# A decoder layer on eight cores: cross heads moved to 32 adjacent rows, keys placed by DMAs, plain down products, and a written order of stages

## The edit

1. The down product of every turn is the plain float32 product; `whi`, `wlo`, `ghi` and `glo` are gone.
2. In the cross attention each head has its own 32 adjacent rows of queries and keys. One scores step of 448 columns over 128 rows becomes four matmuls of 112 columns over 32 rows. `HEADS` is gone: a query stack is one ScalarE copy in place of four DVE multiplications, and the maxima are added by one DVE operation in place of four ScalarE ones.
3. Twelve DMAs for each sequence write the keys to their rows; the `ks` products and their ScalarE copies are gone.
4. The projection is loaded by one DMA in place of eight and placed by four ScalarE copies; `kf` and `qf` work on halves of 64 rows. The causal scores work on 32 rows.
5. `timetable` is replaced by a written order for each engine; `UNITS` could hold an expert for both sequences, but with `ALONE = 8` it holds 16 turns as before.

```diff
-            sp.wait_ge(pool_set, 2)
-            proj = io["proj"].rearrange("(c r) d f -> r d c f", c=2)
-            for r in range(H // 2):
-                sp.dma_start(PD[HD * r:HD * (r + 1), :, F * r:F * (r + 1)], proj[r]).then_inc(pd_loaded, 16)
+            sp.dma_start(PDC, io["proj"].rearrange("(c r) d f -> (r d) c f", c=2)).then_inc(pd_loaded, 16)
...
+            def stack_keys(u):
+
+                sp.wait_ge(ones_set, u + 1)
+                for slot, part, done in ((0, KH, s.xk_hi), (2, KH, s.xk_hi), (1, KL, s.xk_lo)):
+                    sp.wait_ge(done, u + 1)
+                    for g in range(G):
+                        sp.dma_start(KS[u][slot:P:G, :, g, :].bitcast(F32), part[rows_of[g]].bitcast(F32)).then_inc(ks_loaded[u], 16)
+
+            stack_keys(0)
+            stack_keys(1)
             sp.wait_ge(s.h1_ps, 2)
             load_expert(0)
...
-            def gates():
-                for q in range(LAST_TURN):
-
-                    yield f"m{q}.wlo"
-                    pool.wait_ge(w_hi, q + 1)
-                    pool.tensor_tensor(WL[q % 2], SLOTS[SLOT[q]][1], WH[q % 2].bitcast(F32), ALU.subtract).then_inc(w_lo, 1)
...
-                for r in range(4):
-                    yield f"{AB[u]}.ks{r}_sb"
...
-                    act.activation(KS[u][:, c, g:g + 2, :], KB[u][:, :, 0:SE], ACT.Identity, bias=ONEROW[:, 0:1]
-                                   ).then_inc(ks_sb, 1)
...
-                            act.wait_ge(half.mT_ps, n + 1)
-                        ins = act.activation(QS[n % 2][maxrows, :, j, :], MB[u][2][maxrows, 0:G * S].rearrange("p (g q) -> p g q", g=G),
-                                             ACT.Copy, scale=HEADS[maxrows, j:j + 1])
-                    ins.then_inc(half.qm_sb, 1)
+                    yield f"{AB[u]}.stack{c}_sb"
+                    act.wait_ge(qs_ps, n + 1)
+                    act.activation(QS[n][:], MB[u][1 + c][:, 0:G * S].rearrange("p (g q) -> p g q", g=G), ACT.Copy).then_inc(qs_sb, 1)
...
-                    act.activation(WH[q % 2], SLOTS[SLOT[q]][1], ACT.Copy).then_inc(w_hi, 1)
...
-                        dve.tensor_tensor(qs[:, g], MB[u][g % 2][:, 0:S].unsqueeze(1).to_broadcast([P, G, S]),
-                                          HEADS[:].unsqueeze(2).to_broadcast([P, G, S]), ALU.mult).then_inc(qs_sb, 1)
...
+                    yield f"{AB[u]}.turned{c}"
+                    dve.wait_ge(half.mT_ps, n + 1)
+                    v = QS[n][:].rearrange("p g q -> p (g q)")
+                    dve.tensor_tensor(v, MB[u][2][:, 0:G * S], v.bitcast(F32), ALU.add).then_inc(half.qm_sb, 1)
...
-                        dve.tensor_tensor(GL[q % 2].rearrange("p f q -> p (f q)"), GU[q % 2][:],
-                                          GH[q % 2][:].rearrange("p f q -> p (f q)").bitcast(F32), ALU.subtract).then_inc(g_lo, 1)
...
-                    for t in range(2):
-                        g = 2 * (r % 2) + t
-                        rows = slice(Q * g, Q * g + Q)
-                        ins = product(KB[u][:, t, 0:SE], [(SK_HI[rows, :], KH[rows, r // 2, :]), (SK_LO[rows, :], KL[rows, r // 2, :])])
-                    ins.then_inc(ks_ps, 1)
...
-                    for g in range(G):
-                        ins = pe.transpose(MB[u][2][0:Q, g * S:(g + 1) * S], MHL[:, g * MAXROWS:g * MAXROWS + Q].bitcast(F32),
-                                           ident[0:S, 0:S])
+                    for h in range(H):
+                        g, j = divmod(h, G)
+                        ins = pe.matmul(MB[u][2][rows_of[j], g * S:(g + 1) * S], MHL[:, h, :].bitcast(F32), ident[0:S, 0:S], start=True, stop=True)
...
-                            pe.matmul(banks[k % len(banks)][0:KT, 0:G * S], KS[u][:, c, g, kc * KT:(kc + 1) * KT],
-                                      QS[n % 2][:, g].rearrange("p j q -> p (j q)"), start=True, stop=True).then_inc(st_ps, 1)
+                            for g in range(G):
+                                ins = pe.matmul(banks[k % len(banks)][0:KT, g * S:(g + 1) * S], KS[u][rows_of[j], c, g, kc * KT:(kc + 1) * KT],
+                                                QS[n][rows_of[j], g, :], start=True, stop=True)
+                            ins.then_inc(st_ps, 1)
...
-                    pe.matmul(PS[0:S, 2 * u + t % 2, 0:G * S], QPT[u][:, t, :], KPT[u][:], start=True, stop=True).then_inc(parts[u].cs_ps, 1)
+                    for i in range(GQ):
+                        ins = pe.matmul(PS[0:S, 2 * u + t % 2, i * S:(i + 1) * S], QPT[u][rows_of[t], i, :], KPT[u][rows_of[t], :], start=True,
+                                        stop=True)
+                    ins.then_inc(parts[u].cs_ps, 1)
...
-                            for g, w in ((GH, 0), (GH, 1), (GL, 0)):
-                                ins = pe.matmul(PS[0:S, q % 2, 0:D], g[q % 2][:, f, :], weights[w][:, f, :],
-                                                start=(f == 0 and g is GH and w == 0), stop=(f == EC - 1 and g is GL))
+                            ins = pe.matmul(PS[0:S, bank_of(q, unit.seqs[u]), 0:D], g[:, f, u, :], w2[:, chunk, :],
+                                            start=(chunk == 0), stop=(chunk == EC - 1))
```

More of the change, by code:

```diff
@@ L48, with loads, completes, bank_of @@
 EXPERT = DC * 2 * FE + EC * D
[L51 to L56, removed]
+Unit = namedtuple("Unit", "expert seqs chunks")
+ALONE = 8
+UNITS = [*[Unit(e, (0,), range(EC)) for e in range(ALONE)],
+         *[Unit(e, (0, 1), range(h * EC // 2, (h + 1) * EC // 2)) for e in range(ALONE, E) for h in range(2)],
+         *[Unit(e, (1,), range(EC)) for e in reversed(range(ALONE))]]
+N_UNITS = len(UNITS)
+VISITS = [e for k, e in enumerate(u.expert for u in UNITS) if not k or UNITS[k - 1].expert != e]
+LAST_UNIT = [q for q, u in enumerate(UNITS) if q + 1 == N_UNITS or UNITS[q + 1].expert != u.expert]
+N_SLOTS = 5
+def loads():
+    held, used, out, of = {}, {}, [], []
+    for v, e in enumerate(VISITS):
+        if e not in held:
+            k = len(held)
+            if k == N_SLOTS:
+                again = {x: next((w for w in range(v, len(VISITS)) if VISITS[w] == x), len(VISITS)) for x in held}
+                gone = max((x for x in held if used[x] < v - 1), key=lambda x: (again[x], -used[x]))
+                k = held.pop(gone)
+                out.append((k, e, used[gone]))
+            else:
+                out.append((k, e, None))
+            held[e] = k
+        used[e] = v
+        of.append((held[e], sum(k == held[e] for k, *_ in out)))
+    return out, of
+LOADS, VISIT_LOAD = loads()
+UNIT_LOAD = [VISIT_LOAD[next(v for v, last in enumerate(LAST_UNIT) if q <= last)] for q in range(N_UNITS)]
+def completes(q):
+    return EC - 1 in UNITS[q].chunks
+ADDS = [(q, u, 2 * ((unit.expert - ALONE) % 2) + u if len(unit.seqs) > 1 else q % 2)
+        for q, unit in enumerate(UNITS) if completes(q) for u in unit.seqs]
+def bank_of(q, u):
+    last = q if completes(q) else q + 1
+    return next(bank for p, v, bank in ADDS if (p, v) == (last, u))
+def added_before(q, bank):
+    return max([n + 1 for n, (p, _, b) in enumerate(ADDS) if b == bank and p < q], default=0)
+def sums_to(q, u):
+    return 1 + [(p, v) for p, v, _ in ADDS].index((q, u))
+FIRST_JOINT = ALONE
+LAST_OF = [max(q for q, u, _ in ADDS if u == v) for v in range(NB)]
 ROWS = ["b_out", "gamma", "beta", "b2", "bp", "ln1_w", "ln2_w"]
@@ L81 @@
 AB = "AB"
[L89 to L96, removed]
@@ L100 @@
[L100 to L124, removed]
@@ L128 @@
[L128 to L155, removed]
@@ L189, in softmax_stages @@
[L189 to L201, removed]
@@ L256 @@
-ARRIVES = {"A.xT": 3.0, "A.qk0": 5.8, "A.kf0": 6.5, "A.v": 8.8, "B.xT": 7.2, "A.ctxT0": 10.5, "A.xk0": 11.8, "A.xv0": 13.1, "A.x_bias": 15.5,
-           "A.wo": 17, "A.h0": 23, "A.xq0": 28, "B.ctxT0": 30, "lam0": 15.5, "init": 8.5}
-HOP, SETTLE = .25, .1
-SPARE = (("B.qf_sb", "A.values0.0"), ("A.pv1_sb", "B.values0.0"), ("B.pv1_sb", "m1.up0"))
-GAP, TURN_US = .35, .1
-PATIENCE = .05
-URGENT = {("rest_a", "A"): 200, ("maxima", "B"): 200, ("gates", "m"): -200}
-def timetable(**ways):
-    needs = {}
-    for way in ways.values():
-        last = {}
-        for k, (stage, engine, us, *follows) in enumerate(way):
-            of = {f: HOP for f in (*(follows or [s[0] for s in way[max(k - 1, 0):k]]), *AFTER.get(stage, []))}
-            needs[stage] = (engine, us, of)
-            for f in last.get(engine, []):
-                of.setdefault(f, 0)
-            last[engine] = [stage]
-    for stage, (_, _, of) in needs.items():
-        if stage.startswith("B.") and "A" + stage[1:] in needs:
-            of.setdefault("A" + stage[1:], 0)
-        for f in of:
-            if needs[f][0] == needs[stage][0]:
-                of[f] = min(of[f], 0 if needs[f][0] == "PE" else SETTLE)
-    urgent = {stage: URGENT.get((name, stage[0:1]), 0) for name, way in ways.items() for stage, *_ in way}
-    users = {stage: [] for stage in needs}
-    for stage, (_, _, of) in needs.items():
-        for f in of:
```

(216 more changed lines are left out.)

307 lines of the change are left out of this document (138 added, 169 removed).

## The program it belongs to

```python
x = LN(x + linear_attention_and_mlp(x))          # 16 heads of 16, 64 features for each head
x = LN(x + cross(x, ctx))
x = LN(x + ffn(x))                               # causal attention, then 8 experts

def cross(query, ctx):                           # 16 heads, two halves of 8 dimensions each
    a1 = softmax(q1 * SCALE @ k1.T) @ v          # 112 queries, 375 keys
    a2 = softmax(q2 * SCALE @ k2.T) @ v
    return rms(a1 - lam * a2) * subln_w * (1 - LAMBDA_INIT) @ Wp.T + bp

def experts(h):                                  # top 2 of 8 by weight, but every expert is computed
    for e in range(8):
        g = silu(h @ w1[e].T) * (h @ w3[e].T)    # 112 x 512 for each sequence
        out += (g @ w2[e].T) * wfull[:, e]
```

## The kernel as it stood

| | before |
|---|---|
| time, median of 3 | 258.04 us |
| profiled execution, span of the slowest core | 261.1 us |
| TensorE matmul busy | 235.9 us (90%) |
| weight loads busy | 193.6 us (74%) |
| VectorE busy | 160.0 us (61%) |
| ScalarE busy | 109.8 us (42%) |
| GpSimd busy | 80.2 us (31%) |
| DMA moved | 24.58 MB |
| share of the chain of work that ended last: PE / POOL / ACT / DVE | 62% / 10% / 9% / 7% |

### One profiled run, no edit

The page is one execution under the profiler, slowest core; times in us unless marked ns, Lnnn a source line. Parts: engine busy times, 40 slices in busy tenths (PEclk is TensorE's granted clock), DMA queues, the critical chain, the costliest instruction groups (busy, mean ns, idle before and its releaser), DMA issues.

```text
span 261.1 us, 4572 instructions; the slowest of 8 cores (250.5 to 261.1 us)
## 1 busy us (share of the span) xinstructions
PE 235.9 (90%) x1848; PEld 193.6 (74%) x1848; DVE 160.0 (61%) x314; ACT 109.8 (42%) x200; POOL 80.2 (31%) x107
## 2 busy tenths in 40 slices
PE   5996999999999979999998895998999989988992
PEld 3783779776886646687645694995989988888881
DVE  0315343423895955889882286888856987777742
ACT  1061345231136886326568721343544533333310
POOL 8404011113000120042232274652735346443301
PEclk9998589955999999999999998999999999999998
DMA  4699500000006930600000410444500002872000
GB/s 107 159 252 350 170 3 0 3 1 0 0 4 241 363 122 3 228 15 0 4 0 3 187 56 0 147 187 176 216 3 1 3 1 51 295 282 117 0 0 18
DMA packets 9276, 24.58 MB, mean 94 GB/s; under 512 B 1546, under 2 KB 5816, under 8 KB 7848
## 3 DMA queue, kind: packets, MB, share of 16 engines
q1 hardware_dynamic: 8876, 23.91, 26.8%
q10 hardware_dynamic: 380, 0.38, 0.4%
HBM read 24.07 MB, written 0.23 MB: 93 GB/s over the span
## 4 chain that ended last, share of the span: by engine, by line
PE 62%; POOL 10%; ACT 9%; DVE 7%; DMA 5%; issue 4%; SPq 2%; POOLq 0%; ACTq 0%; DVEq 0%
PE psum L1274 27%; PE psum L1627 8%; POOL LOWS L743 7%; PE psum L1475 5%; DMA B<-in_b 5%; PE psum L1500 4%; ACT QS L853 3%; PE psum L1513 3%; PE psum L1283 3%; PE psum L1432 3%; ACT QS L829 2%; PE psum L1288 1%; PE psum L1563 1%; SPq L564 1%; POOL SMX L664 1%
## 5 line engine op out<-in xcount | busy, mean ns | idle before, releaser
L1274 PE MATMUL psum<-TT,FF_RAW 128*128 128x112 f32 x320 | 39.1, 279 | 0.0
L1274 PEld LDWEIGHTS psum<-TT,FF_RAW 128*128 128x128 f32 x320 | 38.1, 195 | 1.0 <-issue 0.7
L1254 DVE TENSOR_TENSOR KHL<-GU,GH 128x448 fp32r<-128x448 f32 x15 | 29.5, 1965 | 10.2 <-ACT GH L870 10.0
L1072 DVE TENSOR_REDUCE MX<-psum 112x1 f32<-112x375 f32 x64 | 31.2, 537 | 3.1 <-PE psum L1475 2.9
L840 ACT ACTIVATE STAGE<-psum 125x448 f32<-125x448 f32 x48 | 24.0, 545 | 8.2 <-PE psum L1500 7.5
L662 POOL TENSOR_TENSOR SM<-SM,EPSV 112x1 f32<-112x1 f32 x10 | 1.9, 192 | 71.8 <-DVE SM L958 60.5
L1274 PE MATMUL psum<-TT,IN_RAW 128*128 128x112 f32 x160 | 21.4, 291 | 1.8 <-DMA IN_RAW<-in_w_qkvT 1.3
L1627 PE MATMUL psum<-QS,GH 128*112 128x256 f32 x60 | 18.4, 307 | 4.8 <-POOL LOWS L743 3.7
L1274 PEld LDWEIGHTS psum<-TT,IN_RAW 128*128 128x128 f32 x160 | 20.3, 205 | 2.5 <-DMA IN_RAW<-in_w_qkvT 1.7
L1475 PE MATMUL psum<-KS,QS 128*112 128x376 f32 x64 | 21.2, 391 | 0.1
L861 ACT ACTIVATE TH<-psum 128x448 f32<-128x448 f32 x16 | 8.7, 542 | 23.9 <-PE psum L1274 23.9
(11 more groups left out here) (211 smaller groups left out, 469.4 us busy)
## 6 DMA issues: line engine op xcount, KB each, us to landing
FF_RAW<-in_w13P SPq DMA_DIRECT2D x6, 1024.0 KB, 4.9
IN_RAW<-in_w13P SPq DMA_DIRECT2D x3, 1024.0 KB, 5.7
LATE_RAW<-in_w13P SPq DMA_DIRECT2D x2, 1024.0 KB, 4.9
PD_RAW<-in_e_w2P SPq DMA_DIRECT2D x3, 512.0 KB, 5.7
KV_RAW<-in_e_w2P SPq DMA_DIRECT2D x3, 512.0 KB, 5.8
CTX_RAW<-in_e_w2P SPq DMA_DIRECT2D x3, 512.0 KB, 6.6
FF_RAW<-in_w1T SPq DMA_DIRECT2D x1, 1024.0 KB, 12.2
FF_RAW<-in_w2T SPq DMA_DIRECT2D x1, 1024.0 KB, 15.9
```

What stands on the lines that cost most here:

```text
L1072: dve.tensor_reduce(MX[:, h:h + 1], MB[u][h % 3][0:S, 0:SK], AX, ALU.max, negate=True).then_inc(mx, 1)
L1254: dve.tensor_tensor(GL[q % 2].rearrange("p f q -> p (f q)"), GU[q % 2][:], GH[q % 2][:].rearrange("p f q -> p (f q)").bitcast(F32), ALU.su ...
L1274: ins = pe.matmul(o, l, r, start=(t == 0), stop=(t == len(parts) - 1))
```

## On the chip

The kernel now needs 5.2% more time.

The changed kernel took 270.29 us (median of 4 runs, 269.06 to 272.0) beside 260.34 us of the kernel before (4 runs, 256.74 to 263.94). The ratio is 1.052, with a 95% interval of 1.039 to 1.065: slower. The ratio leaves out the runs in which one die was held back, so it differs from the quotient of the medians.

A forecast was written before the change was run, and what follows sets the result against it. Late expert turns, before bound by a loop through ScalarE and GpSimd, not TensorE, would become TensorE-bound. From 258 us, less 9 (experts), 3 (start) and 1 (cross attention), 245; plus 3 for order, 248.0 us, 240 to 258 in 8 of 10 cases.

The forecast's parts named there:

- the cross attention: Scores, maxima and projections there: about 12 us more TensorE work against about 13 us removed, net 1 us gained.
- the strongest other way: Cross attention scores bound by weight loads, 10 us stay whole, early experts' waits partly removed: about 264 us; slower by over 2%: 0.14.
- The price of a scores step: Cross attention: four matmuls, each with its own weight load, 0.47 us a step against 0.27; 48 steps, about 10 us more.
- The experts: Expert turns with plain down products: 3 us from late turns, 8 and 2 from first turns, 4 given back; 9 us gained.
- a late turn: Late expert turns: 5.45 us in place of about 5.8, bound by TensorE; 0.37 us saved in each of some eight.
- the up products: TensorE's ups in an expert turn, about 3.72 us, beside 1.73 for the plain down product.
- The start: Start of the kernel: seven of eight projection DMAs, each 0.42 us of issue on the chain, go; 3 us gained.
- The engines' relief: Cross attention: shorter waits for VectorE and ScalarE, which lose masked stacks, four head copies and key copies; about 4 us gained.
- The allowance for the order: Whole kernel: 3 us added to the sum, as a fixed order seldom meets every wait; 245 became 248 us.

## Afterwards

### Why the prediction was wrong

The main cause of the measured outcome: with the scores, maxima and causal scores on 32 rows, TensorE ran the cross attention for long stretches at 1.2 GHz in place of 2.4. From 78 to 156 us its mean granted clock was 0.63, where it was 1.00 before the change. With the very same instructions in the same order, but those products reading 128 rows, the clock there was 0.98, the stretch from the first maxima matmul to the last scores matmul took 70.8 us in place of 91.5, and the kernel took 246.85 us in place of about 270. (Each of those products then adds up four heads, so this kernel only shows the cost.)

The fastest core of one profiled execution of each kernel, in us, shows where the time went. "Down products alone" is the kernel before with nothing changed but the plain float32 down products.

| | before | down products alone | changed | changed, 128 rows |
|---|---|---|---|---|
| until the first VectorE sum of sequence A's attention | 29.8 | 30.4 | 25.3 | 25.3 |
| from there to A's expert input | 107.6 | 107.6 | 130.1 | 107.2 |
| from there to the end | 113.1 | 103.1 | 103.8 | 103.1 |
| span | 250.5 | 241.1 | 259.2 | 235.6 |
| mean granted clock | 0.992 | 0.998 | 0.886 | 0.991 |

- **The step that failed** was the cross attention, forecast as a net gain of 1 us. Its terms were worked out with durations read at a full clock, and the clock was taken as given. On the fastest cores the part that holds it took 130.1 us in place of 107.6; on the slowest, A's expert input came at 163.6 us in place of 149.2, 14 later. With the clock kept, over 128 rows, the same part took 107.2, close to the forecast. A clock that falls never appeared in the prediction, not even in the sentence on the strongest other way, which gave 264 us for a reason (scores bound by weight loads at a cost of 10 us) that is not the main one.
- **The price of a scores step**, one block of keys for a group of four heads, was rightly sized at a full clock: 0.47 us forecast, 0.45 measured (24 matmuls in 2.72 us). At the lower clock it was 0.92. Splitting the scores of the kernel before in four over all 128 rows cost about 7 us (ratio 1.027), less than the 10 forecast. So the number of matmuls and loads explains a part of the way to slower and not the fall in the clock; the same split over 32 rows cost 31 us on top.
- **The experts** were forecast to give 9 us, and gave 9 to 10: from A's expert input to the end the table has 113.1 us before and 103.8 after. The plain down product alone, with no other part of the change, gave all of it (103.1). The mechanism held: a late turn fell from 5.8 to 5.29 us, as GpSimd's subtraction left the loop. The sizes missed a little: 5.45 was forecast, with 3.72 for the up products, which took 3.56.
- **The start** was forecast to give 3 us through seven DMA issues that go. The first VectorE sum of sequence A's attention came at 32.6 us in place of 35.6 on the slowest cores, but at 26.4 in place of 30.4 by the medians of the eight. So the gain was 3 to 5 us. The path is another one, too: a copy on VectorE of 5.98 us now stands in the chain there, so that the nearness of the number is partly chance.
- **The engines' relief** was real, 35 us of VectorE's work and 33 of ScalarE's. In the changed kernel it bought nothing in the cross attention, because TensorE, much of the time at half its clock, had become the bound: it was busy for 77.17 of 78 us.
- **The allowance for the order**, 3 us, was not what failed. With 128 rows the new order and all other parts stand, and the kernel took 246.85 us beside 258.03 of before, where 248 was forecast. That nearness does not prove each term: before the allowance 13 us of gain were forecast, and the fastest cores of the table gained 15, the medians of the times 11. With the down products alone the fastest core took 241.1 us, with the whole change over 128 rows 235.6: where the clock is kept, the rest of the change is worth some 5 us, and they come from the start.

What stays open: the runs show that the 32-row products cause the fall in the clock, not whether it is few rows in themselves or the changes between heights, as the changed kernel too goes back and forth between its 32-row products and the values, over 125 rows. Putting only the scores over 128 rows left the clock at 0.70 from 78 to 156 us and the time at 273.4 us; only the maxima, 0.65 and 277.4 us. Mixing heights in these two has a cost of its own beside the clock: with only the scores over 128 rows the stretch from the first maxima matmul to the last scores matmul took 86.6 us on a core with 21 us of it at 1.2 GHz, where halving the clock for 21 us can add no more than 10 to the 70.8. The rest, at least 5 us, no run isolates; in one place of that trace the scores came 0.35 us after the start of a maxima matmul, in place of 0.10 with both over 32 rows and 0.22 with both over 128.

### What to carry to other kernels

Read the granted clock by stretch before pricing a change to matmuls, and price a change that narrows them at both levels. A product over 32 rows takes as long as one over 128 here: 24 scores matmuls of 112 columns took 2.72 us over 32 rows and 2.56 over 128, both at a full clock. Only overlap between products in different rows could pay for it, and the four matmuls of a scores step all lie in the same 32 rows; against that stood some 20 us lost to the clock. Where a change has a part for the experts and a part for the attention, run each alone: here the down product by itself was worth about 9 us, and the rest, at the lower clock, took that and more away. And do not expect half of a cure to buy half of the time: with only the scores or only the maxima back on 128 rows the kernel was no faster.

### What was not expected of the hardware

**A busy TensorE at the lower clock.** The Trainium skill, page "TensorE: Matmul & The Clock Gate", section Why this matters for your kernels, advises to keep TensorE busy and free of idle gaps so that the clock stays up. By that rule the clock should have stayed up here. The measurement decides otherwise for this kernel: in these three windows of the changed kernel TensorE was busy throughout and had 1.2 GHz (the same columns as above).

```profile
122.00:125.00 3.00, 3.00 (x10) 2.04 (x10) 1.55 (x3) 0.88 (x2) 0.00 (x0) 0.50 0.00 0
125.00:128.00 3.00, 3.00 (x34) 2.30 (x34) 2.55 (x7) 0.55 (x1) 1.12 (x5) 0.50 0.00 0
128.00:131.00 3.00, 3.00 (x26) 2.90 (x29) 1.58 (x5) 1.43 (x3) 0.73 (x2) 0.50 0.00 0
```

The kernel before was no busier in these windows (3.00, 3.00 and 2.81 us) and had a clock of 1.00. Busy time holds the latency of matmuls (one of 112 columns counts 0.27 us and comes every 0.11), so it does not say how full the array was.

**A copy of 32 x 64 numbers on VectorE that took 5.98 us.** It did so on all eight cores, and the other three of its kind took about 0.19. The timeline of the changed kernel shows what ran beside it (start us, us, engine, instruction):

```profile
7.97 5.98 DVE L772 CAST sel<-FOLD 32x64 fp32r<-32x64 f32 x1
...
8.58 5.32 POOL L526 CAST KS<-ONES 128x3008 fp32r<-128x3008 f32 x2
```

GpSimd's fill of the key rows ended at 13.90 us and VectorE's copy at 13.95. No run moved the fill, so that it held the copy is argued from these times, not shown.
